# Residual rows copied by ScalarE into opened PSUM banks, and a second shared product ahead of the expert blocks

### What does this kernel compute?

```python
h = jnp.einsum('nd,edh->enh', x2, e_w1) + e_b1[:, None, :]
h = jax.nn.elu(h)
eo = jnp.einsum('enh,ehd->end', h, e_w2) + e_b2[:, None, :]
y = jnp.einsum('end,ne->nd', eo, gates).reshape(B, T, d)
sh = conv1d_same(xt, sh_w1, sh_b1)     # 9 taps, 128 -> 512
sh = jax.nn.silu(sh)
sh = conv1d_same(sh, sh_w2, sh_b2)     # 1 tap, 512 -> 128
sh = jnp.transpose(sh, (0, 2, 1))
z = residual + y + sh
mu = jnp.mean(z, axis=-1, keepdims=True)
var = jnp.mean(jnp.square(z - mu), axis=-1, keepdims=True)
return (z - mu) * jax.lax.rsqrt(var + 1e-05) * ln_g + ln_b
```

### What was edited?

Within chunk 3 of the convolution, after `m` = 2, TensorE opens both banks with a bf16 product of ones (its values are not used). ScalarE then copies the residual rows over both banks, and all later products accumulate onto them. The identity product and VectorE's addition are gone. Chunk 0 of the first half's shared product stands ahead of the blocks, chunk 1 at step 3, and the tail begins with chunk 2 for that half.

```diff
--- before.py
+++ after.py
@@ -897,17 +897,23 @@
                         product(c, m, part, part == 2)
                     if c == 2 and m == 2:
                         gate_transpose()
+                    if c == 3 and m == 2:
+                        pe.wait_ge(S("y1_done"), HC - 1)
+                        for bank, tiles in zip(Z_BANKS, TILES):
+                            n = len(tiles)
+                            mm(ps[bank][:, 0:n * D], ones_b[:], ones_b[:].rearrange("p (o d) -> p o d", o=1).broadcast_to([P, n, P]),
+                               start=True, stop=False).then_inc(S("z_open"), 1)
 
             def second_bias(hf):
 
                 lo, hi = HALVES[hf]
                 mm(ps[Z_BANKS[hf]][:, 0:hi - lo], gatesT, b2sh_s[:, lo:hi], start=False, stop=False)
 
-            def shared_down(hf, c, opens=False):
+            def shared_down(hf, c):
 
                 pe.wait_ge(S("tsh_done"), c + 1)
                 for i in TILES[hf]:
-                    mm(z_ps[i], tsh[:, c, i * P:(i + 1) * P], wsh2_s[:, c, :], start=(opens and i == TILES[hf][0]), stop=False)
+                    mm(z_ps[i], tsh[:, c, i * P:(i + 1) * P], wsh2_s[:, c, :], start=False, stop=False)
 
             def last_block(hf):
 
@@ -917,13 +923,13 @@
                 if hf == 1:
                     ins.then_inc(S("z_mm"), 1)
 
-            pe.wait_ge(S("y1_done"), HC - 1)
             pe.wait_ge(S("ld_sh2"), 16)
             pe.wait_ge(S("ld_b2"), 16)
-            residual(Z_BANKS[0], x3, TILES[0])
+            pe.wait_ge(S("x3_in_z"), 2)
+            shared_down(0, 0)
             block_x(0)
             block_x(1)
-            shared_down(1, 0, True)
+            shared_down(1, 0)
             block_up(0)
             for step in range(2, NB + 3):
                 if step < NB:
@@ -931,14 +937,14 @@
                 if step <= NB:
                     block_up(step - 1)
                 if step == 3:
-                    shared_down(0, 0)
+                    shared_down(0, 1)
                 if step == NB + 2:
                     second_bias(0)
                 if step >= 3:
                     block_down(step - 3)
             second_bias(1)
             for hf in (1, 0):
-                for c in range(1, HC):
+                for c in range((2, 1)[hf], HC):
                     shared_down(hf, c)
                 pe.wait_ge(S("hot_done"), 1)
                 pe.wait_ge(S("y_last"), 2)
@@ -1174,6 +1180,9 @@
                     act.wait_ge(S(f"ys_out{j % NY}"), 16 * (j // NY))
                 A(yb[:, j % NY, :], y_ps(j), ACT.Copy, scale=xb[:, j, X_GATE:X_GATE + 1]).then_inc(S("yb_done"), 1)
 
+            for hf in range(2):
+                act.wait_ge(S("z_open"), hf + 1)
+                A(tiles3(ps[Z_BANKS[hf]], len(TILES[hf])), x3[:, TILE_RANGE[hf], :], ACT.Copy).then_inc(S("x3_in_z"), 1)
             tanh(3)
             blocks_x()
             block_exp(0)
@@ -1478,9 +1487,8 @@
             V.scalar_tensor_tensor(y_last[:, 1], yb[:, (NB - 1) % NY, :], 1.0, y_last[:, 0], ALU.mult, ALU.subtract).then_inc(S("y_last"), 1)
             sl = TILE_RANGE[1]
             dve.wait_ge(S("z_mm"), 1)
-            link(V.tensor_tensor(zt[:, sl, :], tiles3(ps[Z_BANKS[1]], len(TILES[1])), x3[:, sl, :], ALU.add))
             dve.wait_ge(S("yg_sp1"), 16)
-            link(V.tensor_tensor(zt[:, sl, :], zt[:, sl, :], yg[:, 0, sl, :], ALU.add))
+            link(V.tensor_tensor(zt[:, sl, :], tiles3(ps[Z_BANKS[1]], len(TILES[1])), yg[:, 0, sl, :], ALU.add))
             dve.wait_ge(S("yg_act1"), 16)
             link(V.tensor_tensor(zt[:, sl, :], zt[:, sl, :], yg[:, 1, sl, :], ALU.add))
             ln_stats(3, zt_t, 1)
```

### Where does the old version spend its time?

The page is one execution under the profiler, slowest core; times in us unless marked ns, Lnnn a source line. Parts: engine busy times, 40 slices in busy tenths (PEclk is TensorE's granted clock), DMA queues, the critical chain, the costliest instruction groups (busy, mean ns, idle before and its releaser), DMA issues.

```text
span 155.2 us, 3246 instructions
## 1 busy us (share of the span) xinstructions
PE 145.1 (94%) x1091; PEld 132.1 (85%) x1091; DVE 121.4 (78%) x356; ACT 77.3 (50%) x206; POOL 85.6 (55%) x84
## 2 busy tenths in 40 slices
PE   7998898999999879999999999999999999999950
PEld 2797697999999638989999979999999999979830
DVE  0088989988965789999486567999999999895771
ACT  2224960215504989980412326677777777741030
POOL 3073799799999984006777600254544455560230
PEclk9999999999999999999999999999999999999995
DMA  4999999995970004502992149999899994104303
GB/s 158 286 396 412 295 214 270 209 124 102 184 127 2 0 0 101 106 0 33 340 347 90 54 120 320 405 361 346 293 326 309 319 314 162 38 34 136 121 0 118
DMA packets 19764, 29.37 MB, mean 189 GB/s; under 512 B 4854, under 2 KB 14198, under 8 KB 19748
## 3 DMA queue, kind: packets, MB, share of 16 engines
q1 hardware_dynamic: 16984, 21.69, 44.6%
q0 software_dynamic: 1840, 6.31, 17.5%
q10 hardware_dynamic: 924, 1.17, 2.5%
HBM read 19.94 MB, written 5.28 MB: 163 GB/s over the span
## 4 chain that ended last, share of the span: by engine, by line
PE 69%; DVE 13%; ACT 7%; POOL 7%; issue 2%; DVEq 0%; POOLq 0%
PE psum L760 17%; PE psum L788 13%; PE psum L802 12%; PE psum L910 4%; PE psum L578 4%; POOL wu_l L495 3%; PE psum L544 3%; PE psum L649 2%; DVE prod L355 2%; PE psum L775 2%; DVE es L1275 2%; DVE pv L364 1%; POOL rstd L444 1%; PE psum L843 1%; ACT x L977 1%
## 5 line engine op out<-in xcount | busy, mean ns | idle before, releaser
L529 POOL DMA_INDIRECT ys_rows<-yb,xid x22 | 21.1, 961 | 25.2 <-ACT yb L1175 25.2
L1165 ACT ACTIVATE wu<-psum,wring 128x128 f32<-128x128 f32 x92 | 26.0, 371 | 11.3 <-PE psum L788 11.3
L1462 DVE SCALAR_TENSOR_TENSOR tb<-psum,wring,wu 128x128 f32<-128x128 f32 x92 | 25.9, 344 | 0.8
L802 PE MATMUL psum<-wring,tb 128*128 128x128 f32 x184 | 24.6, 276 | 0.2 <-DVE tb L1462 0.2
L788 PE MATMUL psum<-xTb,wring 128*128 128x128 f32 x184 | 24.3, 275 | 0.1
L802 PEld LDWEIGHTS psum<-wring,tb 128*128 128x128 f32 x184 | 22.4, 192 | 1.1 <-DVE tb L1462 1.0
L788 PEld LDWEIGHTS psum<-xTb,wring 128*128 128x128 f32 x184 | 22.4, 192 | 0.3 <-issue 0.3
L519 POOL DMA_INDIRECT xs_rows<-xT_s,slot x14 | 13.8, 989 | 14.6 <-DVE slot L1395 10.6
L364 POOL TENSOR_TENSOR pv<-es,vt 128x896 f32<-128x896 f32 (+3 forms) x5 | 16.5, 3410 | 1.2 <-DVE es L1275 1.2
L760 PE MATMUL psum<-dsf_h,wu_h 128*128 128x384 f32 (+1 forms) x48 | 11.6, 352 | 0.0
L666 PE MATMUL psum<-ident_s,pv 128*128 128x128 f32 x98 | 11.3, 272 | 0.0
(11 more groups left out here) (186 smaller groups left out, 285.5 us busy)
## 6 DMA issues: line engine op xcount, KB each, us to landing
wring<-wexp SPq DMA_DIRECT2D x23, 514.0 KB, 4.8
wu<-raw POOLq DMA_DIRECT2D x2, 1536.0 KB, 11.7
raw<-wsh SPq DMA_DIRECT2D x2, 768.0 KB, 9.2
xs_rows<-zero_s SPq DMA_DIRECT2D x1, 1472.0 KB, 15.9
ys_rows<-zero_s SPq DMA_DIRECT2D x1, 896.0 KB, 17.6
xT_s<-xT SPq DMA_DIRECT2D x2, 384.0 KB, 5.5
wu<-wsh SPq DMA_DIRECT2D x1, 768.0 KB, 7.7
wu<-wu_h POOLq DMA_DIRECT2D x1, 768.0 KB, 5.7
```

Of the source, the lines that this page charges most:

```text
L529: pool.indirect_dma_start(ys_dram, bass.IndirectOffsetOnAxis(ap=xid[:, j:j + 1], axis=0), yb[:, j % NY, :], None)\
L802: ins = mm(y_ps(j), tb[:, j % NTT, c, :], wring[:, j % NR, W2 + c * P:W2 + (c + 1) * P], start=(c == 0), stop=(c == HC - 1))
L1165: ins = A(eb[:, j % NEB, c, :], ps[U_BANKS[j % NU]][:, c * P:(c + 1) * P], ACT.Exp, bias=wring[:, j % NR, B1 + c:B1 + c + 1])
L1462: ins = V.scalar_tensor_tensor(tb[:, j % NTT, c, :], ps[U_BANKS[j % NU]][:, c * P:(c + 1) * P], wring[:, j % NR, B1 + c:B1 + c + 1], eb[:, ...
```

### What were the times without the change?

| | us |
|---|---|
| time, median of 3 (lowest, highest) | 157.82 (156.51, 158.57) |
| the profiled execution's own time | 157.07 |
| its span | 155.2 |
| TensorE busy (share) | 145.1 (94%) |
| VectorE busy (share) | 121.4 (78%) |
| ScalarE busy (share) | 77.3 (50%) |
| GpSimd busy (share) | 85.6 (55%) |
| share of TensorE in the chain that ended last | 69% |

### What happened to the run time?

About level: a run takes 0.48% less time than it did.

The changed kernel takes 157.09 us (median of 22 executions, 155.89 to 158.56) against 157.87 us (156.51 to 159.05) for the kernel before. The ratio is 0.9952, with a 95% interval of 0.9928 to 0.9975: 0.76 us less, between 0.39 and 1.14.

The account below looks back on a forecast made before the run. TensorE was taken as the bound: blocks 0.40 us later, tail 0.91 us shorter, sum -0.51 us. With the fetch as cap, 0.3 to 0.5 us less of 157.82 was expected: 157.4 us, range 156.6 to 158.3.

Parts of the forecast that it names:

- first term: Ahead of the blocks: removing the identity (residual) product takes 0.86 us off TensorE.
- TensorE bounds the kernel there: From the end of the shared convolution to the last block, TensorE is never idle for more than a few tenths.
- The steady stage: In the blocks: TensorE alone costs 1.90 us a block (0.11, 0.89 and 0.89).
- The openers cost 0.37 us on TensorE: Inside the last convolution chunk: two added bf16 openers, 896 columns in one pass, take about 0.37 us.
- The blocks begin 0.37 - 0.86 + 0.89 = 0.40 us later: Start of blocks: openers add 0.37, the removed residual product saves 0.86, the moved shared chunk adds 0.89; 0.40 us later.
- The tail gives back 0.91 us, up to a cap set by the fetch: After the blocks: 24 shared products (2.73 us) become 16 (1.82); the first four tiles' fetch, landing near 145.9, caps the gain.
- ScalarE's 4.2 us: Fetch for the first four tiles: issued near 141.3 us, takes 4.2, lands near 145.5 before the change.
- ScalarE's copies and VectorE's addition are off the path: Copies (0.6 and 0.5 us) fit ScalarE's 4.17 us wait; VectorE's addition (0.56) ends before a 0.50 us wait, saving nothing.

### Why the forecast came out, though its first term was wrong

**The main cause.** The gain comes from the move of shared products and, as far as times and traces resolve it, from nothing else: 24 product instructions in the tail of the first half became 16, which is 0.91 us less on TensorE where TensorE holds the end, and the eight were put into a stretch ahead of the blocks where TensorE otherwise waits. The kernel before with only this move took 0.9951 (0.9921 to 0.9981) of its time; the whole change took 0.9952 (0.9928 to 0.9975); the change without the move took 1.0021 (0.9985 to 1.0057). The rest of the change (openers, ScalarE copies, no identity product, no addition on VectorE) brought nothing beside the move: with it the blocks begin 0.42 us later because of the openers, without it 0.48 us later because of the moved products.

**The forecast said: TensorE bounds the kernel there, so removing the identity product saves 0.86 us. This was wrong.** It is the step that failed. Ahead of the blocks TensorE waits for two others: the sorted rows, which GpSimd takes up 21.8 to 22.0 us after the first scatter of sorted rows (from which all positions here are counted), and ScalarE, which first does the last tanh (0.95 us) and then copies `xTb` (0.37). The first expert product (the start of the blocks) stood 1.32 or 1.33 us behind the start of that tanh in six of the eight kernels traced; the others were 1.44, where the rows came later, and 1.79, where TensorE's own work reached past it. With the identity product left out of the kernel before, and nothing put in its place, TensorE waited 1.21 us for the rows and the time was 0.9992 (0.9962 to 1.0022). The identity product had filled the gap to its end, so the chain of waits led through it and it looked like a bound. The one sign in the profile before was a weight load that had been ready early: 0.77 us idle until the sorted rows came, under a product that ran meanwhile. (The steady stage was added up as 0.11, 0.89 and 0.89 to 1.90 us a block; its rows give 0.11, 0.89 and 0.91, which is 1.91. Nothing hangs on it.)

The Trainium skill, Perfetto Trace Analysis, section Identifying the Most-Contended Engine, says that the busy share of matmuls is a poor measure of how near TensorE is to its limit. Its reason is that matmuls are pipelined, which no run here tests. What this case adds is another reason to distrust a full TensorE: it was busy through the stretch, and 0.86 us of that busy time could go with no effect that the times or the trace show.

**The forecast said: The openers cost 0.37 us on TensorE. This was right in size, and on the path for another reason.** They stand ahead of the last two sums of the last chunk. These sums release VectorE's last additions, these the tanh, and that the copy of `xTb`. With the two openers alone put into the kernel before, tanh and first expert product came 0.41 us later.

**The forecast said: The blocks begin 0.37 - 0.86 + 0.89 = 0.40 us later. The number was right, 0.42 measured, the terms not.** The openers alone make 0.41. The shared product in front cost nothing in the changed kernel, since it took the place of the identity product in the gap: with it and without it the first expert product came 23.40 us after the first scatter. Two wrong terms, -0.86 and +0.89, cancelled, and that they did is luck.

**The forecast said: The tail gives back 0.91 us, up to a cap set by the fetch. This was right as TensorE work, 0.67 in the profiled execution.** The fetch of the first four tiles, which the forecast had named as the cap, made TensorE wait 0.20 us there. It took 4.4 us in that execution and 3.9 or 4.0 in those of the seven other kernels; in two of these, with the same 16 products, the tail was 0.89 us shorter than before. ScalarE's half of that fetch was late in the same execution, 4.6 us against 4.0 to 4.3. The forecast had reckoned with ScalarE's 4.2 us, while TensorE waits first for SyncE's, which took 4.0 before. With eight more instructions left out of the tail, TensorE waited 0.42 us for the fetch and the tail shrank by 0.52 us more, not by 0.91.

**The forecast said: ScalarE's copies and VectorE's addition are off the path. This was right.** The copies (1.02 us together) fit into a wait of over 4 us, of which 3.13 were left. The kernel with the unused openers and no copy had its tanh at the same place, 22.07 us. Put back, the addition ended before the fetched rows came, with 0.64 us still to wait.

**The sum.** 0.3 to 0.5 us less was forecast, and 0.76 (0.39 to 1.14) measured, an interval that holds only the upper half of the forecast. The profiled execution of the changed kernel shows only 0.20 us from the first scatter to the end (81.42 to 81.22), and about 0.40 would be there without the wait for its late fetch. Whether the typical execution gains more than 0.4, and by what, stays open: the times don't resolve it.

The trick itself, an unused product before a ScalarE write, is what the Trainium skill, PSUM — Partial Sum Buffer, bears on in its section The four PSUM rules. It says that only TensorE's instructions change the bits that decide between adding and overwriting, and that ScalarE's writes leave them alone. No run here leaves out the opener and keeps the copy.

### What carries over to other kernels?

An operation that ends just where its engine would have to wait anyway shows no gap, and the chain of waits runs through it; before its removal is counted as a gain, look at what else releases the next step and when that was ready (here a DMA that landed 0.04 us ahead of the product's end, and a copy that ended 0.1 us before the next stage). The same place is where work from a bound stage can be put for free. Work that is small but stands ahead of the last sum that others wait for counts in full: here the openers, put behind that sum, might cost less, if their copies can wait; this was not tried. Nor was ScalarE's copy of `xTb` put ahead of its last tanh, which stands between the rows and the first expert product.

### What was not expected of the hardware?

SyncE's 256 KB fetch from DRAM at the end landed 3.9 to 4.0 us after its issue in seven profiled executions, and 4.4 in one, with the same data, size and order. Beside products of 0.11 us each that one outlier is enough to turn a tail bound by TensorE into one bound by a transfer, and to hide half of the gain in the one trace that a comparison would use. The small load of sorted rows (130 KB) was steady at 2.2 to 2.3 us in all eight. The Trainium skill, DMA: Bandwidth & Descriptors, section Anatomy of one DMA — SWDGE (gpsimd) path, gives a transfer a fixed 2.0 us and its bytes at 436 GB/s, an estimate of 2.3 us for this load. The traces agree with it for this load. For the 256 KB fetch it gives an estimate of 2.6 us, and the measured 3.9 us decide. The page fits the figure per DMA for those that GpSimd issues; both loads here were issued by SyncE, and the fetch was one of four issued within 0.9 us on two queues.
